# A group-norm and depthwise 5x5 convolution kernel: setup by row tiles, a tail in two halves, and stores that alternate with reloads

### What is the reference?

```python
# x: (16, 256, 128, 128) float32, weight: (256, 1, 3, 3)
def _build_rpdc_kernel(weight):            # 5x5 kernel: 8 taps, each once with + and once with -
    tap = weight.reshape(C, 1, 9)[:, :, 1:]
    buf = jnp.zeros((C, 1, 25)).at[:, :, POS_IDX].set(tap).at[:, :, NEG_IDX].set(-tap)
    return buf.reshape(C, 1, 5, 5)

def _gn(v, G=32, eps=1e-5):                # mean and variance over 8 channels x 128 x 128
    g = v.reshape(B_, G, C_ // G, H_, W_)
    ...
    return ((g - m) / jnp.sqrt(s + eps)).reshape(v.shape)

x = x + depthwise_conv(_gn(x), _build_rpdc_kernel(weight), padding=2)
```

### Which lines change?

- Setup: the constants come in four copies, one on each quadrant of 32 partitions, in one slot of `xt` and not two. The 40 matmuls go in 5 turns of 8, to four row tiles with a PSUM bank of their own each; VectorE still makes 20 copies.
- ScalarE issues the constants and two of the first four images; SyncE begins with the other two images and loads four quads, not three, before it waits for the matmuls.
- TensorE takes the first sums between turns. The first quad is normalized as soon as its own statistics are there; VectorE makes the sums of quads 1 and 2 with reductions. The numbers of the totals go up by one.
- Each quad: the transfers of the stores of images 2 and 3 alternate with those of the loads of images 0 and 1. SyncE now waits for the store of image 0 before it issues the store of image 2, and for that of image 1 before image 3.
- Tail: the last quad is stored in halves of four channels; SyncE stores the first half, and SyncE and ScalarE two images each of the second.

```diff
@@ -19,6 +19,8 @@
 PERIOD = 5
 DIAGS = 5 + QR - 1
 NJ = DIAGS * PERIOD
+
+TURNS = NJ // (2 * QR)
 CG = 8
 QB = 4
 QUADS = 4
@@ -44,7 +46,7 @@
 CROSSINGS = 2
 
 
-def preact_conv(nc, x, taps, tap_select, band_mask, out):
+def preact_conv(nc, x, taps, band_mask, out):
     B, C, H, W = x.shape
     G = C // CG
     assert H == P and B // QB == QUADS
@@ -90,9 +92,9 @@
         scale = sb("scale", [P, QB])
         shift = sb("shift", [P, QB])
 
-        scratch = xt[0:TAPS, SLOTS - 2:SLOTS].rearrange("p k c w -> p (k c w)")
-        select_t = scratch[:, 0:NJ * P].rearrange("t (j k) -> t j k", j=NJ)
-        taps_t = scratch[:, NJ * P:NJ * P + C]
+
+        scratch = xt[:, SLOTS - 1].rearrange("p c w -> p (c w)")[:, 0:TURNS * 2 * P + C]
+        tap_rows = [slice(q * BLK, q * BLK + TAPS) for q in range(QR)]
 
         wide = ctx.enter_context(nc.psum_tensor("wide", [P, WIDES, 512], F32))
         crossed = ctx.enter_context(nc.psum_tensor("crossed", [P, CROSSINGS, 512], F32))
@@ -106,7 +108,7 @@
         ones_set = sem("ones_set")
         zeros_set = sem("zeros_set")
         bands_zeroed = sem("bands_zeroed")
-        period_made = sem("period_made")
+        period_made = [sem(f"period_made{q}") for q in range(QR)]
         period_kept = sem("period_kept")
         band_made = sem("band_made")
         sum_made = sem("sum_made")
@@ -152,12 +154,23 @@
             for t in range(T - back, T):
                 quads(t, t)
 
+        def load(engine, t, b):
+            for q in QUADRANTS:
+                engine.dma_start(image(t, b)[q * BLK:(q + 1) * BLK], x_q[t // QUADS, t % QUADS, b, q])\
+                    .then_inc(loaded[t % SLOTS][b], 16)
+
+        def store_half(engine, b, half):
+            c = slice(half * CG // 2, (half + 1) * CG // 2)
+            for q in QUADRANTS:
+                engine.dma_start(out_q[G - 1, QUADS - 1, b, q][:, c], image(T - 1, b)[q * BLK:(q + 1) * BLK, c])\
+                    .then_inc(stored[b], 16)
+
         @block.sync
         def _(sp):
-            def load(t, b):
-                for q in QUADRANTS:
-                    sp.dma_start(image(t, b)[q * BLK:(q + 1) * BLK], x_q[t // QUADS, t % QUADS, b, q])\
-                        .then_inc(loaded[t % SLOTS][b], 16)
+            def reload(t, b):
+                if t + SLOTS < T:
+                    sp.wait_ge(stored[b], (t + 1) * 16 * QR)
+                    load(sp, t + SLOTS, b)
 
             def store(t, b):
                 sp.wait_ge(added, (t + 1) * CG)
@@ -165,30 +178,40 @@
                     sp.dma_start(out_q[t // QUADS, t % QUADS, b, q], image(t, b)[q * BLK:(q + 1) * BLK])\
                         .then_inc(stored[b], 16)
 
-            def reload(t, b):
-                if t + SLOTS < T:
-                    sp.wait_ge(stored[b], (t + 1) * 16 * QR)
-                    load(t + SLOTS, b)
-
-            sp.dma_start(select_t, tap_select).then_inc(consts_in, 16)
-            sp.dma_start(taps_t, taps).then_inc(consts_in, 16)
-            sp.dma_start(mask[:, :], band_mask).then_inc(consts_in, 16)
             for t in range(SLOTS):
-                if t == SLOTS - 2:
-                    sp.wait_ge(period_made, NJ)
+                if t == SLOTS - 1:
+                    for q in range(QR):
+                        sp.wait_ge(period_made[q], 2 * TURNS)
                 for b in range(QB):
-                    load(t, b)
-            for t in range(T):
+                    if t > 0 or b % 2 == 0:
+                        load(sp, t, b)
+            def store_and_reload(t, out_b, in_b):
+
+                n = t + SLOTS
+                if n < T:
+                    sp.wait_ge(stored[in_b], (t + 1) * 16 * QR)
+                for q in QUADRANTS:
+                    part = slice(q * BLK, (q + 1) * BLK)
+                    sp.dma_start(out_q[t // QUADS, t % QUADS, out_b, q], image(t, out_b)[part])\
+                        .then_inc(stored[out_b], 16)
+                    if n < T:
+                        sp.dma_start(image(n, in_b)[part], x_q[n // QUADS, n % QUADS, in_b, q])\
+                            .then_inc(loaded[n % SLOTS][in_b], 16)
+
+            for t in range(T - 1):
                 store(t, 0)
                 store(t, 1)
-                store(t, 2)
-                reload(t, 0)
-                store(t, 3)
-                reload(t, 1)
+                store_and_reload(t, 2, 0)
+                store_and_reload(t, 3, 1)
                 reload(t, 2)
                 reload(t, 3)
+
+            for half in range(2):
+                sp.wait_ge(added, (T - 1) * CG + (half + 1) * CG // 2)
+                for b in range(QB if half == 0 else QB // 2):
+                    store_half(sp, b, half)
             for b in range(QB):
-                sp.wait_ge(stored[b], T * 16 * QR)
+                sp.wait_ge(stored[b], (T + 1) * 16 * QR)
 
         @block.tensor
         def _(pe):
@@ -284,7 +307,7 @@
                         if what.stop == 2:
                             pe.wait_ge(sum_made, (t + 3) * QB)
                             pe.nop(nofuse=True)
-                    total(rows, what, t + 3)
+                    total(rows, what, t + 4)
 
                 for c in range(CG):
                     pairs = t * PAIRS + c // 2
@@ -301,20 +324,27 @@
                     pe.nop(nofuse=True)
                     channel(t * CG + c, j, c, statistics if c == EVENT and not last else None)
 
-            pe.wait_ge(consts_in, 48)
-            for j in range(NJ):
-                if j >= 4 and j % 2 == 0:
-                    pe.wait_ge(period_kept, j // 2 - 1)
-                nc.tensor.matmul(wide[:, j // 2 % 2, j % 2 * C:(j % 2 + 1) * C], select_t[:, j, :], taps_t,
-                                 start=True, stop=True).then_inc(period_made, 1)
-            pe.wait_ge(ones_set, 2)
-            pe.wait_ge(sum_made, QB)
-            total(lower, slice(1, 2), 1)
-            total(upper, slice(1, 2), 1)
+
+            pe.wait_ge(consts_in, 16 * (QR + 1))
+            for turn in range(TURNS):
+                for k in range(2):
+                    for q in range(QR):
+                        if turn > 0 and k == 0:
+                            pe.wait_ge(period_kept, (turn - 1) * QR + q + 1)
+                        chosen = scratch[tap_rows[q], (turn * 2 + k) * P:(turn * 2 + k + 1) * P]
+                        nc.tensor.matmul(wide[:, q, k * C:(k + 1) * C], chosen, scratch[tap_rows[q], TURNS * 2 * P:TURNS * 2 * P + C],
+                                         start=True, stop=True).then_inc(period_made[q], 1)
+                if turn == 2:
+                    pe.wait_ge(ones_set, 2)
+                    pe.wait_ge(sum_made, QB)
+                    total(lower, slice(1, 2), 1)
+                    total(upper, slice(1, 2), 1)
             pe.wait_ge(square_made, QB)
+            total(lower, slice(0, 1), 2)
+            total(upper, slice(0, 1), 2)
             pe.wait_ge(sum_made, 2 * QB)
-            total(lower, slice(0, 2), 2)
-            total(upper, slice(0, 2), 2)
+            total(lower, slice(1, 2), 3)
+            total(upper, slice(1, 2), 3)
             pe.wait_ge(period_kept, NJ // 2)
             pe.wait_ge(zeros_set, ZEROS)
             in_steps(pe, quads, 2, 2, 2)
@@ -325,8 +355,8 @@
         def _(act):
             def sum_x(t, j, b):
                 act.wait_ge(loaded[j % SLOTS][b], ((t - j) // SLOTS + j // SLOTS + 1) * 16 * QR)
-                if not isinstance(t, int) or t >= 2:
-                    act.wait_ge(totals_made, t - 1)
+                if not isinstance(t, int) or t > 0:
+                    act.wait_ge(totals_made, t + 1)
                 if b > 0:
                     act.wait_ge(sum_made, t * QB + b)
                 elif not isinstance(t, int) or t > 0:
@@ -335,7 +365,7 @@
                                      accum_out=sums[:, 1, b:b + 1]).then_inc(sum_made, 1)
 
             def make_mean(t, j):
-                act.wait_ge(totals_made, t + 1)
+                act.wait_ge(totals_made, t + 1 if isinstance(t, int) and t == 0 else t + 2)
                 nc.scalar.activation(minus_mean[:, j % SLOTS, :], totals[:, 1, :], ACT.Identity, scale=-1.0 / N_ALL)\
                     .then_inc(mean_made, 1)
 
@@ -350,7 +380,7 @@
                                      accum_out=sums[:, 0, b:b + 1]).then_inc(square_made, 1)
 
             def take_root(t, j):
-                act.wait_ge(totals_made, t + 2)
+                act.wait_ge(totals_made, t + 2 if isinstance(t, int) and t == 0 else t + 3)
                 if not isinstance(t, int) or t >= 1:
                     act.wait_ge(shift_made, t)
                 nc.scalar.activation(var, totals[:, 0, :], ACT.Identity, bias=eps[:, :], scale=1.0 / N_ALL)\
@@ -383,6 +413,11 @@
                     for b in range(QB):
                         sum_x(t + 3, j + 3, b)
 
+            for q in range(QR):
+                act.dma_start(scratch[tap_rows[q]], taps[q]).then_inc(consts_in, 16)
```

(52 more changed lines are left out.)

### Where does the old version spend its time?

One profiled execution on the slowest core, in us unless ns is written; L12 is line 12 of the kernel. 1 busy time (PEld: TensorE's weight loads), 2 busy tenths in 40 slices (PEclk: granted clock), 3 DMA queues, 4 the chain that ended last, 5 costly groups with the idle time before them and its releaser, 6 DMA issues.

```text
span 2198.9 us, 74115 instructions
## 1 busy us (share of the span) xinstructions
PE 2141.8 (97%) x25688; PEld 1557.5 (71%) x25688; DVE 1868.0 (85%) x2723; ACT 1875.3 (85%) x3074; POOL 1494.4 (68%) x1285
## 2 busy tenths in 40 slices
PE   6899999999999999999999999999999999999997
PEld 5577777777777777777777777767777777777775
DVE  2788888888888888888888888888888888888886
ACT  3988888888888888888888888889889889889881
POOL 1477766777766777766777767777767777667775
PEclk9999999999999999999999999999999999999998
DMA  9499999999999999999999999999999999999995
GB/s 170 108 244 253 250 257 253 252 254 254 254 255 252 254 252 260 252 252 255 253 253 255 254 255 255 251 253 256 252 251 256 250 253 255 252 255 251 256 250 149
DMA packets 1114422, 538.50 MB, mean 245 GB/s; under 512 B 65697, under 2 KB 1114281, under 8 KB 1114281
## 3 DMA queue, kind: packets, MB, share of 16 engines
q1 hardware_dynamic: 1114288, 537.32, 98.5%
HBM read 268.62 MB, written 268.44 MB: 244 GB/s over the span
## 4 chain that ended last, share of the span: by engine, by line
PE 36%; POOL 36%; issue 22%; ACT 2%; SPq 2%; POOLq 1%; DVE 1%; DMA 1%; ACTq 0%; DVEq 0%
POOL xt L417 31%; PE wide L208 26%; PE crossed L215 8%; POOL bands L411 4%; PE wide L308 2%; PE totals L272 1%; SPq L159 1%; POOLq L415 1%; SPq L165 1%; ACT unused L348 1%; ACT u L366 1%; DMA xt<-x_dram 0%; ACT unused L334 0%; DVE patches L459 0%; DVE z L476 0%
## 5 line engine op out<-in xcount | busy, mean ns | idle before, releaser
L208 PE MATMUL wide<-patches,bands 64*64 64x480 f32 x12288 | 1937.7, 572 | 10.3 <-DVE patches L459 8.1
L417 POOL TENSOR_TENSOR xt<-xt,z 128x532 f32<-128x532 f32 x1024 | 1337.1, 1322 | 654.5 <-DVE z L476 653.8
L208 PEld LDWEIGHTS wide<-patches,bands 64*64 64x64 f32 x12288 | 980.6, 132 | 244.0 <-issue 28.1
L215 PE MATMUL crossed<-patches,bands 64*64 64x128 f32 x12288 | 989.3, 273 | 14.2 <-DVE z L476 2.5
L215 PEld LDWEIGHTS crossed<-patches,bands 64*64 64x64 f32 x12288 | 751.7, 132 | 311.1 <-issue 265.7
L467 DVE STREAM_TRANSPOSE z<-wide 128x960 f32<-128x960 f32 x512 | 605.8, 1183 | 195.0 <-PE wide L208 180.7
L459 DVE STREAM_TRANSPOSE patches<-u 128x1216 f32<-128x1216 f32 x512 | 718.7, 1404 | 6.9 <-ACT u L366 6.9
L348 ACT ACTIVATE unused<-xt,minus_mean 128x1024 f32<-128x1024 f32 x512 | 588.8, 1150 | 22.0
L366 ACT ACTIVATE u<-xt,shift,scale 128x1024 f32<-128x1024 f32 x512 | 594.4, 1232 | 2.0 <-DVE shift L448 1.4
L334 ACT ACTIVATE unused<-xt 128x1024 f32<-128x1024 f32 x512 | 543.9, 1062 | 43.0 <-DMA xt<-x_dram 25.1
L476 DVE STREAM_TRANSPOSE z<-crossed 64x256 f32<-64x256 f32 x1024 | 458.5, 448 | 45.7 <-PE crossed L215 9.9
(11 more groups left out here) (20 smaller groups left out, 144.7 us busy)
## 6 DMA issues: line engine op xcount, KB each, us to landing
xt<-x_dram SPq DMA_DIRECT2D x2048, 128.0 KB, 3.2
out_dram<-xt SPq DMA_DIRECT2D x2048, 128.0 KB, 2.7
xt<-tap_select_dram SPq DMA_DIRECT2D x1, 160.0 KB
xt<-taps_dram SPq DMA_DIRECT2D x1, 8.0 KB
mask<-band_mask_dram SPq DMA_DIRECT2D x1, 15.0 KB
```

Source lines behind the costliest of these rows:

```text
L208: return nc.tensor.matmul(wide[halves[half], (j * CG + c) % WIDES, 0:WIDE * BLK], weights(c, rows, shift, half), moving(j, c, rows, shift) ...
L215: return nc.tensor.matmul(crossed[halves[1 - half], (j * PAIRS + c // 2) % CROSSINGS, at:at + CROSSED * BLK], weights(c, rows, shift, half ...
L417: nc.gpsimd.tensor_tensor(result, result, z[:, c % ZR, :, 0:OUTW], ALU.add).then_inc(added, 1)
```

### What were the times without the change?

| | |
|---|---|
| median of 3 runs | 2199.9 us (2198.48 to 2203.06) |
| the profiled execution: its own time, its span | 2200.69 us, 2198.9 us |
| TensorE busy, granted clock (mean) | 2141.8 us (97%), 0.997 |
| VectorE, ScalarE, GpSimd busy | 1868.0 us, 1875.3 us, 1494.4 us |
| moved by DMA | 538.5 MB, mean 245 GB/s; mostly 250 to 257 GB/s in the middle slices |

### What was expected?

The prediction took compute (TensorE and GpSimd) to set the pace narrowly, with DMA nearly always busy. From 2199.9 us it took 29 for the setup and 4 for the tail: about 2167 us, range 2152 to 2180.

### Did it help?

New time over old: 1.0038, so close to no change.

| | before | changed |
|---|---|---|
| median of 14 runs | 2201.39 us (2197.43 to 2204.21) | 2209.37 us (2204.13 to 2216.75) |
| ratio to before | | 1.0038, 95% interval [1.0029, 1.0047] |
| the profiled execution: its own time, its span | 2200.69 us, 2198.9 us | 2209.7 us, 2207.1 us |

The change is 0.38% slower. The lines of the changed kernel that answer to the earlier trace rows, from its chain of waits (start us, us, what): the first convolution matmul now starts at 38.14 us, not 60.91, and the last add at 2197.72.

A forecast was written before the change was run, and what follows sets the result against it.

The forecast's parts named there:

- the setup: Before the first convolution matmul: that matmul starts at 31 to 32 us instead of 60.9, 29 us earlier.
- the tail: Behind the last add: half of the 2 MB of stores go out before, saving 1 MB at about 254 GB/s, 4 us.
- I count the alternation as nothing: In the quads between start and end: the new order of the transfers was put at no cost or gain.
- compute sets the pace: In the quads: TensorE and GpSimd form the chain and set the pace narrowly, with DMA busy 98.5%.
- 0.5 us a quad to spare: In the quads: SyncE waits for adds about 0.5 us a quad (96.1 less 32.2 us, over 128), taken as slack.
- The rival named in the forecast: In the quads: earlier wait for the first store costs 1 us a quad, some 60 us after slack; about 2227 us; slower 0.06.
- The copies: In the setup: 20 copies bound the overlapped spreading matmuls, 13.8 us, from about 8 us to near 22 us.
- the reductions for quad 2: In the first quad: they replace the same sums that ScalarE used to make there, so they were counted as nothing.

### Why was the prediction wrong?

The main cause: in each quad (8 channels of 4 images) the new order makes SyncE wait for the store of image 0 before it issues the store of image 2, with four transfers behind it instead of eight. A store lands 2.7 us after its issue (median) and a transfer is issued each 0.51 us, so four cover 2.1 us and SyncE stands still. With the new setup and tail and the old order of transfers the kernel took 2173.1 us; with those waits alone put back, nothing alternating, 2201.1 us; the whole change took 2209.4 us. So the waits make 28 of some 36 us.

**The forecast.** It took 29 us off for the setup and 4 us for the tail, counted the order of the transfers as nothing, and came to 2167 us, with 2152 to 2180. The kernel took 2209.4 us and was 0.38% slower than before.

**The step that failed** is "I count the alternation as nothing". That meant the whole new order of the transfers, the earlier waits included. The forecast read from the chain of waits that compute sets the pace, and from the waits of SyncE that its queue had 0.5 us a quad to spare. The chain has hardly any DMA on it (1% of the span; SyncE's issues are 2%) because the queue was just ahead, not because it was far ahead: in the 1500 us of the middle ScalarE already waited for loads 25 times, 12.4 us. And the 0.5 us was too much: 63.9 us over 128 quads counted the end of the run, where SyncE waits for the last adds. In those 1500 us it was 29.2 us, about 0.3 us a quad. The new wait takes 0.37 us each time that it stalls (34.5 us over 93), and the alternation uses up room as well. With the room spent, ScalarE waits for loads 85.1 us instead of 25.1, and each quad is 0.26 us longer.

**The rival named in the forecast was the right mechanism, too dear and given too small a chance.** It said: the queue runs dry by 1 us a quad, half of it covered by slack, and the time is 2227 us; "slower" had 0.06. The profile of the kernel before held what sizes it: the landing time of a store (last column, us) less the time to issue the transfers behind it, 2.7 - 2.1 = 0.6 us.

```profile
out_dram<-xt SPq DMA_DIRECT2D x2048, 128.0 KB, 2.7
```

That rule then held in both directions, though it gives somewhat too much. With four transfers behind it a wait that stalled took 0.37 us in the changed kernel, and 0.52 us with the waits alone. With two (1.0 us covered, 1.7 left) it took 1.5 us and the kernel 2332 us; with seven (3.6 us covered) there were no waits for stores, and the changed kernel took 2181 us with six of eight pairs still alternating.

On this the Trainium skill's page "DMA: Bandwidth & Descriptors", section "Anatomy of one DMA — SWDGE (gpsimd) path", says of transfers that GpSimd issues that most of their fixed cost is the receipt of the last write, heaviest where HBM is written. How the 2.7 us of a store that SyncE issues divide up, no run here shows. The same section of the Trainium skill says that a wait for a semaphore is done by the issuing sequencer, ahead of dispatch, and not by the DMA engines. The trace agrees: the gaps lie on SyncE, between issues, 34.5 us in all.

**The alternation itself** is the smaller part. On top of the early waits it costs 7 us by the ratios (1.0038 against 1.0007, intervals apart). With four pairs and no early wait it costs nothing (2172.3 us against 2173.1); with six, and seven transfers behind the wait, 4 us by ratios whose intervals overlap. In the 1500 us of the middle SyncE's wait for adds falls from 25.3 us in the old order to 13.0 with four pairs and 9.9 with six: alternating takes time from the queue, and shows only once the room is gone. The traces say where that time goes. The mean length of a quad there, taken from ScalarE's mean of one quad to that of the next, less SyncE's waits, is what 32 issues take: 16.1 to 16.3 us in the four kernels where nothing alternates, 16.4 with four pairs, 16.5 in the three with six or eight. So with six or eight pairs alternating lengthens the issues by 0.2 to 0.3 us a quad, most of the room. Its other part is small: the wait for the store of image 3, which has five transfers behind it instead of eight, stalled six times in the changed kernel, 1.6 us in all. Why the issues take longer is open.

**Setup and tail were both over-sized, the tail by a wrong limit.** Together they were put at 33 us; with the old order of the transfers they gave 27.0 us (2200.05 to 2173.08), in the traces of before and changed 25.3.

- The setup gave 22.8 us, not 29. The copies were to run without gaps from 8 us and end near 22 us; they began at 9.9, took 12.4 us instead of 13.8, and ended at 28.8, with 6.5 us of gaps. Each turn of four copies, 2.48 us, was followed by 1.35 us of waiting for the next matmuls, since each turn's matmuls wait for the same banks to be emptied; in the diff the second half of the first bank stands behind the first halves of all four, the last of which waits for the fourth copy (read from the code, not tested). And behind the third turn the first sums stand ahead of the next matmuls on TensorE; they wait for the last image of the first quad, issued by ScalarE, which had landed only at 18.25 us. That made the gap 2.40 us. Nor were the reductions for quad 2 free: the first of them stands ahead of the first transposition, which began at 36.56 us where the normalized images were there at 35.64, 0.9 us later. All this shows in the timeline of TensorE's first turn, VectorE's copies and reduction, and ScalarE's last sum and normalization (in brackets the idle time before, and what ended it):

```profile
7.83 2.09 PE L335 MATMUL wide<-xt 8*128 8x256 f32 x16 [7.83 <-DMA mask<-band_mask_dram]
...
13.77 2.48 DVE L559 COPY periods<-wide 128x512 f32<-128x512 f32 x4 [1.35 <-PE wide L335]
...
17.61 2.48 DVE L559 COPY periods<-wide 128x512 f32<-128x512 f32 x4 [1.35 <-PE wide L335]
18.25 1.06 ACT L364 ACTIVATE unused<-xt 128x1024 f32<-128x1024 f32 x1 [2.67 <-DMA xt<-x_dram]
...
22.50 2.48 DVE L559 COPY periods<-wide 128x512 f32<-128x512 f32 x4 [2.40 <-PE wide L335]
...
30.99 4.65 ACT L396 ACTIVATE u<-xt,shift,scale 128x1024 f32<-128x1024 f32 x4 [2.49 <-DVE shift L489]
...
35.42 1.22 DVE L549 TENSOR_REDUCE sums<-xt 128x1 f32<-128x1024 f32 x1 [1.08 <-PE totals L295]
```

- The page "TensorEngine Tiling (Array Packing)" of the Trainium skill warns, under "PSUM Bottleneck", that behind tiled matmuls the copies out of PSUM may become the limit. The trace agrees: 16 passes in four row tiles take 2.09 us, 0.13 us each, where a pass took 0.43 us before (34.5 over 80), and the 20 copies of 0.68 us are then the larger part of the turns.
- The tail gave 2.5 us, not 4. The forecast halved the bytes; the limit is the count of issues. In the kernel before, 16 issues had filled 8.1 of the 10.6 us behind the last add. In the changed one SyncE was still issuing the stores of the quad before until 2193.43 us, a microsecond after the first four channels were added (2192.44 us), and then needed 11.75 us for 24 transfers of 64 KB, 0.49 us each. The two timelines have it, first the last 16 stores of the kernel before, then of the changed kernel the stores of the quad before, of the last quad by SyncE, and by ScalarE:

```profile
2188.29 8.05 SPq L165 DMA_DIRECT2D out_dram<-xt  x16
```

```profile
2189.32 4.11 SPq L195 DMA_DIRECT2D out_dram<-xt  x8
...
2193.48 11.75 SPq L165 DMA_DIRECT2D out_dram<-xt  x24
...
2199.01 3.87 ACTq L165 DMA_DIRECT2D out_dram<-xt  x8
```

### What carries over to other kernels?

When a wait for a transfer moves forward in a queue's program, compare its landing time with the time to issue what still stands behind it; the difference is about what the queue loses at each pass, here 0.6 us where 0.4 to 0.5 was measured and 1.7 where 1.5 was. Set that against the room that the queue has in the steady stretch alone, read from what it waits for there, not from a mean over the run. A chain of waits with hardly any DMA on it says that the queue is ahead, and not by how much.

### What did the runs show of the hardware that was not expected?

- A transfer of 64 KB takes as long to issue on SyncE as one of 128 KB when they follow closely: 0.49 us each (24 in 11.75 us), against 0.51 us (8 in 4.11 us) for the stores of 128 KB just ahead of them. Behind a wait for a store the first issue took 0.32 us.
- With eight pairs of stores and loads alternating, the busy share of the DMA engines in the middle stretch is 0.94 at 249 GB/s; with the early waits and no alternation it is 1.01 at 250 GB/s. The shares differ where the bytes do not, and in the kernel before, where SyncE never waited for a store inside the quads, the share was 1.01 as well; so it is no measure of the room left. What makes the difference is open.
